# Expert rows of a routed feed-forward layer in two passes, with the first product in float32r parts

## The edit

- The table has two phases of 56 tiles (112 in all): first choices, then second. A node stands at most once in each phase, so adds within a phase no longer wait for one another; only the first add of the second phase waits, for all those of the first.
- `dispatch` and `expert_rows` become one block. Only the first choices are scattered ahead of the tiles; the 25 groups of second choices are scattered during the first 50 tiles.
- The first product is done as three float32r products of high and low parts. W1 is loaded and split in the new block, between the bias sums, instead of being loaded during `token_routes`; the rows are split on ACT and DVE. The biases b1 and W2 are loaded after the sums are stored.
- Unused places get row numbers of their own past the nodes, written by a store of one number a place.
- The ranking in `token_routes` works on 16 columns a tile instead of 8.
- All loops of the new block are written out.

```diff
-SLOT_TILES = (2 * N + NE * (P - 1)) // P
-SLOT_TILES += -SLOT_TILES % 2
-SLOT_ROUNDS = -(-SLOT_TILES // 4)
+CHOICES = 2
+PHASE_TILES = (N + NE * (P - 1)) // P
+PHASE_TILES += -PHASE_TILES % 4
+SLOT_TILES = CHOICES * PHASE_TILES
+SLOT_ROUNDS = SLOT_TILES // 4
...
-        self.sums_dram = nc.dram_tensor("token_sums", [(NT + 1) * P, D], F32, kind="Internal").ap()
+        self.sums_dram = nc.dram_tensor("token_sums", [(NT + SLOT_TILES) * P, D], F32, kind="Internal").ap()
...
+                    pool.iota(spare_rows, [[P, SLOT_TILES]], base=NT * P, channel_multiplier=1,
+                              allow_small_or_imprecise_dtypes=True).then_inc(spare_ready, 1)
...
-                    sp.wait_ge(zeroed, 2)
-                    sp.dma_start(c.slot_in.rearrange("(t p) d -> p t d", p=P),
-                                 bc(empty.unsqueeze(1), [P, SLOT_TILES, SW])).then_inc(filled, 16)
+                    sp.wait_ge(zeroed, 1)
+                    slots = c.slot_in.rearrange("(t p) d -> p t d", p=P)
+                    sp.dma_start(slots, bc(empty.unsqueeze(1), [P, SLOT_TILES, SW])).then_inc(filled, 16)
                     sp.wait_ge(filled, 16)
+                    sp.wait_ge(spare_ready, 1)
+                    with nc.allow_non_contiguous_dma("one number a slot"):
+                        sp.dma_start(slots[:, :, D], spare_rows).then_inc(filled, 16)
+                    sp.wait_ge(filled, 32)
...
+    GR = CHOICES * NE
+    HALF_TILES = NT // 2
...
-                sp.dma_start(c.rows_b[:, 0:NE * 2 * HE].rearrange("p (e k n) -> p e k n", e=NE, k=2),
-                             w1.rearrange("e (k p) n -> p e k n", p=P)).then_inc(w_loaded, 16)
-                sp.wait_ge(w_loaded, 16)
...
+def routed_experts(c, gates, w1, b1, w2, b2, out):
...
+        def rows_landed(eng, phase):
+            for u in range(RG):
+                eng.wait_ge(landed[u], scattered(u, (phase + 1) * GROUPS2))
+        def results_stored(eng, tiles):
+            for u in range(4):
+                eng.wait_ge(stored[u], tiles // 4 * 16)
...
+                def load_w1(e):
+                    need(sp, w1_split, e - 1)
+                    sp.dma_start(w1_raw[e % 2], w1[e].rearrange("(k p) n -> p k n", p=P)).then_inc(w1_in[e % 2], 16)
+                sp.dma_start(b2_sb, b2).then_inc(b2_loaded, 16)
+                load_w1(0)
+                load_w1(1)
...
+                    if g % 3 == 2 and g // 3 + 2 < NE:
+                        load_w1(g // 3 + 2)
+                for t in range(S):
+                    if t % PT == 0:
+                        rows_landed(sp, t // PT)
+                    need(sp, turned, t - 3)
+                    need(sp, out_ready, t - 3)
+                    sp.dma_start(x_in[:, t % 4, :], c.slot_in[t * P:(t + 1) * P, :]).then_inc(arrived[t % 4], 16)
+                results_stored(sp, S)
...
+                def stage_rows(n):
+                    g, j, to = n % GROUPS2, n // GROUPS2, rows[n % RG]
+                    need(a, landed[n % RG], scattered(n % RG, n))
+                    a.activation(to[:, :, 0:D], c.rows_a[:, g * 2 * D:(g + 1) * 2 * D].rearrange("p (t d) -> p t d", t=2),
...
+                def take_rows(t):
+                    a.wait_ge(turned, t + 1)
+                    need(a, up, t - 1)
+                    need(a, x_split, t - 1)
+                    a.activation(x_t[0][:, t % 2].bitcast(F32R), c.ps[:, t % 2 * 512:t % 2 * 512 + D],
+                                 ACT.Copy).then_inc(x_high, 1)
...
+                for n in range(GROUPS2):
+                    for g in range(2 * n, min(2 * n + 2, GROUPS2)):
+                        stage_gates(g)
+                    stage_rows(n)
+                    if n == GROUPS2 - 8:
+                        sums_stored(a)
+                        a.dma_start(b1_sb.rearrange("p (e n) -> p e n", e=NE),
+                                    b1.rearrange("(a e) n -> a e n", a=1).broadcast_to([P, NE, HE])).then_inc(b1_loaded, 16)
+                        a.dma_start(w2_sb.rearrange("p (e k n) -> p e k n", e=NE, k=K2),
+                                    w2.rearrange("e (k p) n -> p e k n", p=P)).then_inc(w2_loaded, 16)
+                take_rows(0)
+                take_rows(1)
+                gelu(0)
+                for t in range(S):
+                    take_act(t)
+                    if t + 2 < S:
+                        take_rows(t + 2)
+                    if t + 1 < S:
+                        gelu(t + 1)
+                    if t % 2 == 0 and t // 2 < GROUPS2:
+                        stage_rows(GROUPS2 + t // 2)
+                results_stored(a, S)
...
+                def first(t, e):
+                    pe.wait_ge(x_split, t + 1)
+                    need(pe, biased, t - 1)
+                    to = c.ps[:, (2 + t % 2) * 512:(3 + t % 2) * 512]
+                    for k in range(2):
+                        cols = bass.ds(e * 2 * HE + k * HE, HE)
+                        mm = split_matmul(pe, to, [x[:, t % 2, k * P:(k + 1) * P] for x in x_t],
+                                          [w[:, cols] for w in w1_parts], k == 0, k == 1)
+                    mm.then_inc(up, 1)
...
+                turn_gates(0)
+                for g in range(GROUPS2):
+                    if g + 1 < GROUPS2:
+                        turn_gates(g + 1)
+                    add_bias(g)
+                pe.wait_ge(b_added, GROUPS2 + 2)
+                flip(0)
+                flip(1)
+                pe.wait_ge(w1_split, NE)
+                experts = load_experts(pe, 0)
+                first(0, experts[0])
+                pe.wait_ge(w2_loaded, 16)
+                for t in range(S):
+                    if t % 4 == 0 and t:
+                        experts = load_experts(pe, t // 4)
+                    second(t)
+                    if t + 1 < S:
+                        first(t + 1, experts[t % 4 + 1])
+                    if t + 2 < S:
+                        flip(t + 2)
+                    third(t, experts[t % 4])
...
+                def split_w1(e):
+                    cols = slice(e * 2 * HE, (e + 1) * 2 * HE)
+                    raw = w1_raw[e % 2].rearrange("p k n -> p (k n)")
+                    v.wait_ge(w1_in[e % 2], e // 2 * 16 + 16)
+                    take_high(v, w1_parts[0][:, cols], raw).then_inc(w1_high, 1)
+                    v.wait_ge(w1_high, e + 1)
+                    take_low(v, w1_parts[1][:, cols], raw, w1_parts[0][:, cols]).then_inc(w1_split, 1)
+                def split_rows(t):
+                    v.wait_ge(x_high, t + 1)
+                    need(v, up, t - 1)
+                    take_low(v, x_t[1][:, t % 2], c.ps[:, t % 2 * 512:t % 2 * 512 + D], x_t[0][:, t % 2]).then_inc(x_split, 1)
...
+                for g in range(GROUPS2):
+                    add_sums(g)
+                    if g % 3 == 2:
+                        split_w1(g // 3)
+                split_rows(0)
+                split_rows(1)
+                v.wait_ge(b1_loaded, 16)
+                v.wait_ge(w1_split, NE)
+                sums_stored(v)
+                experts = load_experts(v, 0)
+                bias(0, experts[0])
+                for t in range(S):
+                    if t % 4 == 0 and t:
+                        experts = load_experts(v, t // 4)
+                    if t + 1 < S:
+                        bias(t + 1, experts[t % 4 + 1])
+                    if t + 2 < S:
+                        split_rows(t + 2)
+                    result(t)
...
-                def body(t, slot):
-                    pool.wait_ge(numbered, t + 1)
-                    pool.wait_ge(out_ready, t + 5)
+                def scatter_rows(n):
+                    g, j = n % GROUPS2, n // GROUPS2
+                    pool.wait_ge(staged, n * 3 + 3)
+                    pool.sem_inc(gate, 1)
+                    for t in tiles_of(g):
+                        m = P if t < NODE_TILES - 1 else LAST_ROWS
+                        pool.indirect_dma_start(c.slot_in[:, :],
+                                                bass.IndirectOffsetOnAxis(ap=c.slots[0:m, t * 2 + j:t * 2 + j + 1], axis=0),
+                                                rows[n % RG][0:m, t % 2, :], None).then_inc(landed[n % RG], 16)
+                def add_results(t):
+                    slot = t % 4
+                    pool.wait_ge(token_ready, t + 1)
+                    pool.wait_ge(out_ready, t + 1)
                     pool.sem_inc(gate, 1)
                     pool.indirect_dma_start(c.sums_dram[:, :], bass.IndirectOffsetOnAxis(ap=token[:, slot:slot + 1], axis=0),
                                             y_out[:, slot, :], None, compute_op=ALU.add).then_inc(stored[slot], 16)
-                    pool.wait_ge(stored[slot], (t - slot) * 4 + 16)
-                    pool.sem_inc(out_free, 1)
-                tiles(pool, 4, body)
+                pool.iota(ids, [[P, NT]], base=0, channel_multiplier=1,
+                          allow_small_or_imprecise_dtypes=True).then_inc(numbered, 1)
```

(224 more changed lines are left out.)

241 lines of the change are left out of this document (19 added, 222 removed).

## The computation

```python
def _L1_ffn_ref(x, gamma, beta, Wr, br, W1, b1, W2, b2):   # E=8, K=2, D=256, H=512
    mu = jnp.mean(x, axis=-1, keepdims=True)
    var = jnp.mean(jnp.square(x - mu), axis=-1, keepdims=True)
    xn = (x - mu) * jax.lax.rsqrt(var + EPS) * gamma + beta
    logits = jnp.einsum('bsd,de->bse', xn, Wr) + br
    top_vals, top_idx = jax.lax.top_k(logits, K)
    w = jax.nn.softmax(top_vals, axis=-1)
    w_full = jnp.einsum('bsk,bske->bse', w, jax.nn.one_hot(top_idx, E, dtype=w.dtype))
    y = jnp.zeros(x.shape[:-1] + (DOUT,), x.dtype)
    for e in range(E):
        h = jax.nn.gelu(jnp.einsum('bsd,dh->bsh', xn, W1[e]) + b1[e], approximate=False)
        y_e = jnp.einsum('bsh,hd->bsd', h, W2[e]) + b2[e]
        y = y + y_e * w_full[..., e, None]
    return y
# the kernel's output is x + _L1_ffn_ref(layernorm(x)[None], ...)[0]
```

## Baseline

| what | value |
|---|---|
| median of 3 runs | 5998.88 us (5998.45 to 6000.68) |
| span of the profiled execution | 5992.5 us |
| busy share of the span: PE, DVE, ACT, POOL | 75%, 65%, 34%, 49% |
| expert rows, first tile's transposes to the end of the span | 5440.1 to 5992.5 us |
| adds to `token_sums`, 106 of them, busy on POOL | 165.8 us, 1564 ns each |

### Its profile

How to read it: one execution, slowest core, us unless ns; L and a number is a source line. 1 busy time by engine, 2 the same in 40 slices (tenths; PEclk the granted TensorE clock), 3 DMA queues, 4 the chain that set the end, 5 groups by cost and what they waited for, 6 DMA issues and landing times. The chain is left out here.

```text
span 5992.5 us, 93885 instructions
## 1 busy us (share of the span) xinstructions
PE 4505.5 (75%) x23436; PEld 3409.7 (57%) x23437; DVE 3875.6 (65%) x7190; ACT 2042.4 (34%) x4777; POOL 2938.7 (49%) x2826
## 2 busy tenths in 40 slices
PE   0789999999589999999859859664655555356996
PEld 0656666666476666666649859653433343334554
DVE  6678888888667888888766657695444444732332
ACT  0145555555415555555533324330000000223332
POOL 0067777776017777777400012306777777053332
PEclk6899999999899999999979979896677777558998
DMA  6466666665246666666430030013333333133333
GB/s 93 161 195 198 192 190 190 191 190 172 62 159 202 197 192 189 190 192 191 128 96 0 0 112 1 8 37 96 102 104 104 104 104 104 43 125 85 54 54 83
DMA packets 357916, 732.54 MB, mean 122 GB/s; under 512 B 73235, under 2 KB 205225, under 8 KB 357377
## 3 DMA queue, kind: packets, MB, share of 16 engines
q0 software_dynamic: 194912, 575.52, 34.0%
q1 hardware_dynamic: 156372, 143.87, 8.7%
q10 hardware_dynamic: 6350, 9.60, 0.5%
HBM read 627.96 MB, written 107.19 MB: 123 GB/s over the span
## 5 line engine op out<-in xcount | busy, mean ns | idle before, releaser
L1009 POOL DMA_INDIRECT rows_a<-kv_scratch,att_idx x848 | 863.0, 1018 | 888.0 <-ACT att_idx L1046 643.0
L752 POOL DMA_INDIRECT rows_a<-k_scratch,sage_sum_idx x832 | 797.8, 959 | 452.5 <-issue 450.1
L1009 POOL DMA_INDIRECT rows_c<-kv_scratch,att_idx x816 | 877.1, 1075 | 268.5 <-issue 241.9
L1467 PE MATMUL ps<-rows_a 128*128 128x258 f32 x1664 | 612.0, 532 | 466.9 <-DMA rows_a<-k_scratch,sage_sum_idx 325.2
L1147 PE MATMUL ps<-attention_rows_b,att_work 128*128 x3328 | 851.4, 396 | 49.1 <-DVE att_work L1255 30.4
L1066 ACT ACTIVATE attention_rows_b<-ps x1664 | 649.3, 390 | 588.0 <-PE ps L1161 409.0
L1467 PEld LDWEIGHTS ps<-rows_a 128*128 128x128 f32 x1664 | 419.0, 264 | 659.6 <-DVE sage_rows_b L1445 410.4
L1445 DVE TENSOR_TENSOR sage_rows_b<-sage_rows_b,ps 128x258 f32 x832 | 353.0, 424 | 557.5 <-PE ps L1467 355.2
L1147 PEld LDWEIGHTS ps<-attention_rows_b,att_work 128*128 128x128 f32 x3328 | 598.4, 192 | 164.5 <-issue 88.9
L1161 PE MATMUL ps<-rows_a,att_work 128*128 128x264 f32 x1696 | 515.8, 430 | 63.1 <-issue 51.9
L1161 PE MATMUL ps<-rows_c,att_work 128*128 128x264 f32 x1632 | 504.6, 429 | 36.5 <-issue 30.1
(11 more groups left out here) (418 smaller groups left out, 9492.5 us busy)
## 6 DMA issues: line engine op xcount, KB each, us to landing
kv_scratch<-rows_c SPq DMA_DIRECT2D x100, 256.0 KB
slot_in<-rows_c SPq DMA_DIRECT2D x1, 13674.0 KB
rows_a<-slot_in SPq DMA_DIRECT2D x106, 129.0 KB, 2.0
rows_a<-kv_scratch,att_idx POOLq DMA_INDIRECT x848
rows_a<-k_scratch,sage_sum_idx POOLq DMA_INDIRECT x832, 2.7
rows_c<-kv_scratch,att_idx POOLq DMA_INDIRECT x816
h_scratch<-rows_a SPq DMA_DIRECT2D x2, 6400.0 KB
rows_a<-h_scratch SPq DMA_DIRECT2D x50, 256.0 KB
```

What stands on the lines that cost most here:

```text
L752: pool.indirect_dma_start(ring[:, slot, 0:D], None, table, bass.IndirectOffsetOnAxis(ap=idx[:, slot:slot + 1], axis=0)).then_inc(landed[sl ...
L1009: pool.indirect_dma_start(r.halves[h][:, u, 0:KV], None, c.kv_dram[:, :], bass.IndirectOffsetOnAxis(ap=idx[:, slot:slot + 1], axis=0)).the ...
L1467: mm = pe.matmul(c.ps[:, to:to + nw], s_buf[:, q, u, :], rhs, start=True, stop=True)
```

## A guess before measuring

The prediction took the serial add to bound the expert rows before, with PE nearly full behind it. Tiles -95 us, start about 5 us earlier and ranking about +8 us net -92 us: 5907 us, range 5873 to 5945.

## Measured

Faster: a run takes 1.7% less time than it did.

| | before | after |
|---|---|---|
| median | 5999.78 us (5998.45 to 6001.53) | 5897.94 us (5891.04 to 5899.32) |
| ratio, 95% interval | | 0.983 (0.9818 to 0.9842) |
| span of the profiled execution | 5992.5 us | 5897.6 us |

The kernel is 102 us faster by the medians, 95 us between the two profiled executions. The median forecast, 5907 us, is 9 us above the measured one.

What follows compares the result with a forecast made beforehand.

Steps and rivals of the forecast that it cites:

- 3.81 us of DMA and 1.03 us until the next issue: Expert rows before: the serial chain of adds, 3.81 us of DMA then about 1 us, 4.84 us a tile.
- reading the early stage: Expert rows before: while four output buffers hide the adds, two tiles take 8.42 us, so PE needs 4.21 each.
- 3.78 us a tile: Expert rows after: PE sets the pace, 4.21 - 0.43 = 3.78 us a tile, 423 us for 112 tiles.
- 5 x 0.23 + 0.40 = 1.55 us: First product on PE: six float32r products at an estimated 1.55 us replace plain float32 at 1.98 us.
- the 95 forecast: Expert rows: 112 tiles in 423 us against about 106 x 4.9 = 518 us before, a change of -95 us.
- The start: 5 us forecast: Front of the stage: the first tile comes about 5 us ahead of 5440.12 us.
- 4 us a group: Front of the stage: 25 bias groups stay a chain, an estimated 4 us each, 100 us in all.
- a forecast of 8: Ranking in `token_routes`: the wider ranking costs about 8 us.
- The forecast that they hide under PE: Expert rows: the second scatters, and the splits, hide under PE.
- The forecast's rival for a slower time: Expert rows: adds don't overlap or second scatters delay them; 4.84 us pace, start 5 us later, about 6030 us; slower 0.06.

## Review

### Why the prediction was right

**Main cause of the measured outcome.** Before, every add to `token_sums` waited until the one before had landed, and the adds came every 4.88 us over the stage, while PE needed only 4.21 us a tile. With the choices in two passes no row of a pass meets another, the wait goes, and PE sets the pace: 3.86 us a tile over 112 tiles. From the first tile to the last add the stage went from 525.7 to 442.9 us, -83 of the 95 us by which the two traces differ. The new kernel with that one wait put back took 6058.11 us, 152 us more, and was slower than the kernel before (ratio 1.0083), since it has six more tiles and the scatters stand in the same chain. With the float32 product of before and no wait, the first and last add lay 463.1 us apart, against 512.6 before and 428.6 after: about 50 us come from the wait, with the six more tiles already paid, and 34 from the faster product, which could count once the wait was gone.

**The wait bounds the kernel before.** The prediction said that 3.81 us of DMA and 1.03 us until the next issue make a serial chain. This was right, and so was reading the early stage, where the four output buffers still absorb the adds, as the pace that PE alone would keep: with the wait gone and the old product a tile took 4.17 us, against 4.21 read there. The Trainium skill, DMA: Bandwidth & Descriptors, section "Anatomy of one DMA — SWDGE (gpsimd) path", fits a DMA issued from GpSimd as about 2.0 us fixed plus the bytes at 436 GB/s, most of the fixed part the receipt of the last write. The trace agrees with the sum: for 128 KB that makes an estimated 2.3 us, and 3.81 us less the 1.56 us that POOL is busy issuing is 2.25 us. How much of it is the receipt, no run here shows. With the wait in place, a faster product did not shorten the chain (6058.11 us with it, 6057.08 without); not waiting did.

**Float32r parts: worth something only once the wait is gone.** With only the float32r product undone, the kernel took 5939.51 us, 37 us more than after (ratio 0.9891 against 0.983). With it undone and the wait put back, it took 6057.08 us, against 6058.11 with the wait alone: nothing. Of the 102 us, 65 come without the float32r product (ratio 0.9891 to before) and 37 with it.

**The term that was mis-sized: 3.78 us a tile, measured 3.86.** The prediction took 1.98 us for the first product before and 5 x 0.23 + 0.40 = 1.55 us for six float32r matmuls, a gain of 0.43 us. Both are durations, whose last part overlaps the next matmul. What the pace feels is the spacing from the first start to the next instruction's start: 1.81 us before, 1.49 after, as the first of the six also stands 0.33 us ahead of the second and not 0.23. The gain of the product is 0.32 us, of the tile 0.35. Over 112 tiles the 0.08 us are 9 us, most of the 12 us by which the stretch, at 83 us, stayed behind the 95 forecast.

**The start: 5 us forecast, 26 us measured within the block.** Part of the mechanism was seen: the 25 bias sums are a chain of matmuls, addition and copy, with a weight split in every third, put at 4 us a group and measured at 3.8. With half of the scatters moved away, the last scatter was issued 3.7 us later after than before (5417.7 against 5414.0 us), in a block that began 13.3 us later; that is 9.6 us gained. What kept it from more, and the forecast did not name: POOL sat 59.5 us waiting for rows from ACT, 4.9 of them because ACT first waited for the stores of the sums to issue the load of W2. What was missed is the rest. Before, the load of the first tile was issued just behind the 4 MB load of W2, which took 14.1 us to land, and PE had its first tile 14.6 us after the last row had landed; after, W2 is loaded while the last first choices are scattered, and the tile follows in 2.3 us. That is 12 us, read from the two traces and not tested by a run of its own. The last scatter also landed 7.6 us after its issue instead of 11.5, another 4 us. The wider ranking cost 5.8 us for a forecast of 8. The errors of the start and of the tile's pace have opposite signs, and another 7.5 us lie ahead of the changed stages, so it is partly luck that the total came closer than its terms.

**Moving the scatters.** With all second choices scattered ahead of the tiles the kernel took 5962.62 us, 58 us more, and the tiles ran no faster (434 us for 112, against 432). The forecast that they hide under PE held, with POOL at 34 of 50 us at most.

**The forecast's rival for a slower time**, adds that don't overlap in their queue or are held up by the second scatters, doesn't hold. While second choices are scattered the adds come in pairs 1.9 us apart, and from 5560 to 5600 us each still landed within 3.7 to 4.2 us of its issue, so two were on their way at once. Past the scatters an add mostly comes every 3.8 to 3.9 us and lands 3.8 us after its issue (median; 3.6 to 4.3), so there adds hardly overlap: what the change saves there is the gap between a landing and the next issue, and an add that waited for the one before could not keep PE's pace.

**What is not told apart.** The written-out loops, the place of the W2 load and the wider ranking were not undone one by one. The written-out loops can't be the main cause, since the kernel that kept them and had the wait was slower than the kernel before. One thing differs besides on ACT: its table load (1,283 ns) ran 53 times in the expert rows before and once after. PE had no idle time in the stretches that give 4.21 and 3.87 us a tile, so these loads set neither pace.

### What to carry to other kernels

Where a chain of waits shows one DMA after another, ask first whether its data makes the order necessary; ordering the rows so that neighbours never meet took the tile from 4.9 to the 4.2 us of PE, and the saving on PE, worth nothing until then, took it to 3.9. Work out a faster PE stage by start-to-start spacings and never by durations, and look whether the first small load of a stage stands behind a large one. When the profile names an engine as the releaser, compare how far ahead its last result ran: here it was three tiles ahead, and the true release was the landing.

### What the runs showed of the hardware that was not expected

- After a wait on a DMA's landing POOL started the next indirect DMA 0.79 us later in the written-out code and 1.03 us later in the loop of the kernel before (1.27 us at a turn of the loop, 5551.72 - 5550.45). Between two indirect DMAs without a wait POOL's idle time is 0.30 us.
- The unused places got their row numbers by a store of 14,336 single numbers of 4 bytes. It was issued at 3571.0 us. The share of the DMA engines in the window from 3550 to 3600 us was 0.92, against 0.33 in the kernel before, and 0.00 in the next window. So it took at most 29 us, beside matmuls that kept PE busy for 50.00 of the 50 us:

```profile
3550.00:3600.00 50.00, 50.00 (x421) 50.00 (x420) 34.11 (x67) 19.26 (x39) 0.00 (x0) 1.00 0.92 113
```

- A pair of plain float32 matmuls of 512 columns held PE for 1.74 to 1.81 us, and the six float32r matmuls in their place for 1.49. The Trainium skill, FP8 and Floating Point Precision, section "TensorE Precision Notes", gives four passes for true FP32; the trace agrees, since 4 x 512 columns at 2.4 GHz make an estimated 0.85 us, or 1.71 us for two. A float32r matmul of 512 columns starts 0.23 us after the one before it, near the 0.21 us that the same estimate gives for one pass, so three of them stay below four passes.
